# Transposing the attention's probabilities in one VectorE instruction, with ScalarE spreading them into diagonal blocks

### What is the reference?

```python
x = x + attn(cond(x, cond_512), ...)      # the part in question
x = x + ffn(cond2(x, cond_512), ...)      # 8 experts and a shared one
x = x + attn1(cond1(x, cond_512), ...)
x = x + ffn1(cond2_1(x, cond_512), ...)
...
# attn, per batch of 32 tokens and head
scores = q @ k.T / sqrt(64)
p = softmax(scores)                       # 32 x 32
out = p @ v
return out.reshape(b, n, 16 * 64) @ w_out + b_out
```

### What was edited?

VectorE transposes the 32x32 blocks of all four batches in one instruction over 128 partitions into a new tile `prT`. ScalarE then copies the 32 partitions of each batch from `prT` into that batch's columns of `pbd`, four copies at the head of its turn, ahead of the work placed there for the later phase. TensorE's value products wait for the copies. ScalarE's part of expert unit 4 moves from turn 4 to the end of turn 3, ahead of the copies. The shared area grows by one tile of 512 columns, and the scratch space for dynamic DMA is set to 1024.

```diff
+    prT = arena([P, HEADS, N])
...
-    d_act = Steps(sem("out_act"), "oT")
+    d_act = Steps(sem("out_act"), "spread oT")
...
# TensorE
             if Do:
-                pe.wait_ge(*d_dve.done("probsT", td))
+                pe.wait_ge(*d_act.done("spread", td))
...
# ScalarE, head of the turn
+            if Do:
+
+                sc_.wait_ge(*d_dve.done("probsT", td))
+                wait_if(sc_, d_pe, "pv", td - 1)
+                for b in range(GB):
+                    rows = slice(b * N, (b + 1) * N)
+                    last = nc.scalar.activation(pbd[rows, :, rows], prT[rows, :, :], ACT.Copy)
+                last.then_inc(d_act("spread"), 1)
             mixing(t, "start")
...
# VectorE
                 dve.wait_ge(*c_pool.done("probs", td))
-                wait_if(dve, d_pe, "pv", td - 1)
-                for b in range(GB):
-                    rows = slice(b * N, (b + 1) * N)
-                    last = nc.vector.transpose(pbd[rows, :, rows], pr[rows, :, :])
-                last.then_inc(d_dve("probsT"), 1)
+                wait_if(dve, d_act, "spread", td - 1)
+                nc.vector.transpose(prT[:], pr[:]).then_inc(d_dve("probsT"), 1)
...
# ScalarE, beside the attention
             elif (t, place) == (3, "end"):
-                units.to(4)
+                units.to(5)
...
-    nc = bass.Bass("TRN2", target_bir_lowering=False)
+    nc = bass.Bass("TRN2", target_bir_lowering=False, dynamic_dma_scratch_size=1024)
```

More of the change, by code:

```diff
@@ L644 @@
 SHARED = (START + START_ROWS + 2 * HD + D + 2 * 2 * D + 3 * INNER + PAIRS * D + 5 * AT + (2 + TILES) * P
-          + (3 + 1) * 2 * INNER + (1 + 1 + 2) * PAIRS * P + 3 * HEADS * N + HEADS * P)
+          + (3 + 1) * 2 * INNER + (1 + 1 + 2) * PAIRS * P + 4 * HEADS * N + HEADS * P)
 UNITS_F, UNITS_G = 2 * EX0, 2 * EXPERTS
```

### What does the profiler show before the change?

One profiled execution on the slowest core, in us unless ns is written; L12 is line 12 of the kernel. 1 busy time (PEld: TensorE's weight loads), 2 busy tenths in 40 slices (PEclk: granted clock), 3 DMA queues, 4 the chain that ended last, 5 costly groups with the idle time before them and its releaser, 6 DMA issues.

```text
span 345.7 us, 5403 instructions; the slowest of 8 cores (338.6 to 345.7 us)
## 1 busy us (share of the span) xinstructions
PE 245.2 (71%) x1537; PEld 196.4 (57%) x1537; DVE 225.4 (65%) x499; ACT 126.7 (37%) x272; POOL 106.4 (31%) x107
## 2 busy tenths in 40 slices
PE   1659878988999699999882640064462639699895
PEld 1314546765889588898761640051460537478794
DVE  0119869795754248357659979999979976833431
ACT  1001452335744821441364371024224124236653
POOL 4013232332112022081144642354332432213123
PEclk9999989899999976776997695558596568999998
DMA  7999820000000000000000000000000000000000
GB/s 181 256 295 284 253 108 2 9 3 2 2 0 2 0 1 3 0 0 2 0 0 4 0 0 0 0 1 1 2 1 0 0 1 2 1 1 2 15 2 16
DMA packets 5321, 12.54 MB, mean 36 GB/s; under 512 B 1911, under 2 KB 4125, under 8 KB 4589
## 3 DMA queue, kind: packets, MB, share of 16 engines
q1 hardware_dynamic: 5293, 12.21, 12.4%
HBM read 11.94 MB, written 0.26 MB: 35 GB/s over the span
## 4 chain that ended last, share of the span: by engine, by line
PE 35%; DVE 26%; issue 15%; SPq 9%; DMA 4%; ACT 4%; POOL 4%; DVEq 1%; POOLq 0%; ACTq 0%
PE ps L898 8%; PE ps L914 8%; PE ps L899 7%; SPq L2480 7%; PE ps L973 4%; DMA shared<-x 4%; DVE shared L1911 3%; DVE shared L1978 3%; DVE shared L511 2%; DVE shared L1834 2%; PE ps L318 2%; ACT L1244 2%; PE ps L932 1%; DVE shared L2034 1%; PE ps L1091 1%
## 5 line engine op out<-in xcount | busy, mean ns | idle before, releaser
L1648 DVE TENSOR_TENSOR p_hid<-p_sil,ps 128x256 f32<-128x256 f32 x68 | 27.9, 418 | 55.6 <-ACT p_sil L1244 55.6
L1244 ACT ACTIVATE p_sil<-ps 128x256 f32<-128x256 f32 x68 | 25.5, 384 | 54.7 <-PE ps L899 52.4
L1091 PE MATMUL ps<-shared,w_w 128*128 128x112 f32 x128 | 18.8, 319 | 18.5 <-DVE shared L1919 9.6
L1091 PEld LDWEIGHTS ps<-shared,w_w 128*128 128x128 f32 x128 | 18.3, 233 | 19.6 <-issue 19.6
L914 PEld LDWEIGHTS ps<-w_w,p_hid 128*128 128x128 f32 x144 | 24.9, 222 | 7.3 <-issue 4.8
L914 PE MATMUL ps<-w_w,p_hid 128*128 128x128 f32 x144 | 25.2, 307 | 3.7 <-DVE p_hid L1648 3.7
L1517 POOL TENSOR_TENSOR p_acc<-p_acc,p_scaled 128x256 f32<-128x256 f32 x16 | 12.6, 788 | 48.3 <-ACT p_scaled L1244 48.0
L898 PE MATMUL ps<-p_yT,w_w 128*128 128x256 f32 x72 | 26.9, 461 | 0.0
L230 PE MATMUL ps<-shared 128*128 128x512 f32 x48 | 25.5, 664 | 1.0 <-ACT shared L358 0.8
L899 PE MATMUL ps<-p_yT,w_w 128*128 128x256 f32 x72 | 25.5, 442 | 0.0
L937 PE MATMUL ps<-w_ident,shared 128*128 128x128 f32 x12 | 3.2, 361 | 30.8 <-DVE shared L1852 23.3
(11 more groups left out here) (242 smaller groups left out, 564.6 us busy)
## 6 DMA issues: line engine op xcount, KB each, us to landing
w_w<-w SPq DMA_DIRECT2D x1, 2304.0 KB
w_w_up<-w_up SPq DMA_DIRECT2D x1, 2048.0 KB
shared<-w_qkv SPq DMA_DIRECT2D x1, 1536.0 KB, 8.9
w_w<-w SPq DMA_DIRECT2D x1, 1152.0 KB
late<-early_rows SPq DMA_DIRECT2D x1, 1067.5 KB, 15.6
w_w_dn<-w_dn SPq DMA_DIRECT2D x1, 1024.0 KB
shared<-w_out SPq DMA_DIRECT2D x1, 512.0 KB, 12.9
shared<-start SPq DMA_DIRECT2D x1, 353.0 KB, 3.5
```

What stands on the lines that cost most here:

```text
L1091: last = nc.tensor.matmul(STATES[n][:, h, 0:KK + D1 * D1], blocks[:, n, h].rearrange("p b n -> p (b n)"), U_[:, n, h, :], start=True, stop ...
L1244: return nc.scalar.activation(out_, in_, func, **kw)
L1648: tt(hid[:, u % RING, :], sil[:, u % RING, :], UP_BANK[u % RING][:, CH:2 * CH], ALU.mult).then_inc(mul, 1)
```

### What were the times without the change?

| | us |
|---|---|
| time, median of 3 runs (346.06 to 346.72) | 346.22 |
| span of the profiled execution, slowest core | 345.7 |
| TensorE matmul busy | 245.2 (71%) |
| VectorE busy | 225.4 (65%) |
| ScalarE busy | 126.7 (37%) |
| GpSimd busy | 106.4 (31%) |

### What was predicted before the run?

VectorE's queue, opening each turn with the transposes, and ScalarE's, beside expert units, were taken to alternate as limits. Turn 2's gain against turn 3's and 4's losses summed to about +1.2 us, cut to +0.9: 347.1 us, between 345.0 and 348.5.

### What happened to the run time?

Slower: a run takes 0.82% more time than it did.

The changed kernel takes 349.52 us (median of 6 runs, 347.26 to 349.86), against 346.22 us before (345.75 to 346.96). The ratio is 1.0082, with a 95% interval of 1.0062 to 1.0101: it is slower by 0.8%.

What follows compares the result with a forecast made beforehand.

Steps and rivals of the forecast that it cites:

- One transpose for four, at about 0.7 us: VectorE, each attention turn: one instruction over 128 partitions lasts as long as one of four, relieving 2.1 us per turn.
- Four copies of 32x512 for 2.5 us: Head of ScalarE's turn: four new copies, estimated at 2.5 us per turn from the exponential's 0.63 us over the same columns.
- Turn 2 gains 0.9 us, turn 1's gain in it: Turn 2, transposes on VectorE's chain: of 2.1 us, 0.9 us credited because copies delay the small copy releasing demodulation matmuls.
- Turn 3's table load 0.85 us later than before: Turn 3 on ScalarE: copies hold the engine until 86.0, 0.85 us later than before, though the turn began 0.9 us earlier.
- Turn 4 loses 0.35 us: Turn 4: value products already waited 0.69 us for transposes; the longer chain adds 0.35 us, kept because TensorE is nearly always busy.
- The sum of 1.2 us at the last residual: All attention turns together: the gain and losses sum to about +1.2 us.
- Some of it may be absorbed, so I say +0.9: Whole kernel: part of the +1.2 us sum may be absorbed, so the predicted loss is +0.9 us.

### Why was the prediction wrong?

The prediction was 347.1 us (345.0 to 348.5), slower by 0.9 us. The kernel became slower by 0.8% (ratio 1.0082, 1.0062 to 1.0101), 349.52 us, outside the range. The direction and the place were right, and the size failed, most of all behind the attention.

The main cause of the measured outcome is ScalarE's four copies at the head of turn 3 (the third of the four turns that transpose probabilities), 2.55 us in front of the table load that opens the expert units' silu. With turn 3 alone put back to VectorE's four transposes the kernel took 347.65 us (ratio 1.003), and the mean span of the cores fell from 345.5 to 343.1 us. With turn 2 put back in both, putting turn 3 back too took the time from 349.06 to 346.95 us and the mean span from 345.8 to 343.7 us. With copies on ScalarE that nobody read, turns 2 and 3 took 32.24 us together, as with the change (32.19 to 32.34). With the same blocks written as late by VectorE they took 31.02 to 31.19 us, and with turn 3 put back 30.62 us.

- One transpose for four, at about 0.7 us: right, 0.71 us. All the transposes together went from 11.2 us (16 of 0.702 us) to 2.8 us.
- Four copies of 32x512 for 2.5 us, from the exponential's 0.63 us: right, 2.55 us.
- Turn 2 gains 0.9 us, turn 1's gain in it: too high. The distance between the residuals (the add that ends each tile) shrank by 0.19 us where the clock held, since the value products wait behind the small demodulation copy, which stands behind the four, and start 0.48 us later in the turn than before. The prediction named this path, but let the copies end near 71 us, where its own numbers (68.87 and 2.5) give 71.4 us. On three of eight cores TensorE also fell to the 1.2 GHz level just there and turn 2 lost 1.2 to 1.3 us, a term that the prediction did not have. With turn 2 alone put back no core fell there, but the kernel took 349.06 us, which the runs don't tell from the change's time.
- Turn 3's table load 0.85 us later than before, in spite of a turn begun 0.9 us earlier: nearly right for the load, which came 1.07 us later counted from the first tile's residual (84.49 - 61.06 against 83.87 - 61.51). For the turn itself it makes a loss of about 1.75 us, and 1.12 us was measured. The load did not get dearer, it came later: it lasts 1.28 us before and after. The Trainium skill puts one table load at 1283 ns ("ScalarE activation tables: per-element evaluation and per-set limits", section "What a function is on this engine"), and the trace agrees.
- Turn 4 loses 0.35 us: 0.06 us on that core. With turns 2 and 3 put back it was 0.36 us (12.42 us, against 12.06 with all four put back), so the term was right by itself, and turn 3's delay hid it.
- The sum of 1.2 us at the last residual: right in size on a core whose clock held, and in part by luck. From the first residual to the last the core took 44.47 us, against 43.48 before, a loss of 0.99 us; a gain put 0.7 us too high stands against two losses put 0.6 and 0.3 us too high. On the three cores that fell in turn 2 the loss was 2.2 to 2.3 us.
- "Some of it may be absorbed, so I say +0.9": this is the step that failed. The way from the last residual to the end did not take the delay up but grew: 239.8 us in the median core, against 237.4 before, 238.45 with all four turns put back and 238.3 with turn 3 alone put back, each from one execution. The code there is the same; the granted clock differs (0.82 against 0.84 over 105 to 170 us in a core with the change and one with turn 3 put back), with the first stretch at half clock some 5 us sooner. I had read the stage behind the attention as one that only shifts.

So of the 2.0 to 2.4 us by which turn 3's copies lengthen the mean core, about 1.3 us are there at the last residual (1.55 to 1.57 us in turns 2 and 3, 0.29 us back in turn 4), and the rest, 0.7 to 1.1 us, comes behind it. The copies of turns 1 and 4 add some 1.1 us to the mean core (343.7 us with turns 2 and 3 put back, 342.6 with all four), which no run places, and turn 2's part takes 0.3 to 0.6 us off. The slowest cores alone would not show the growth behind the attention: they differ by 2.1 us at the last residual (106.27 before, 108.36 after) and by 0.4 us behind it.

The first stretch at half clock goes with turn 3's copies: it came within 18 us of the last residual on 24 of 24 cores of three kernels that have ScalarE make them, and on 13 of 38 without, the two cores left out that ran the whole attention at a lowered clock. That the clock makes the way to the end longer is read from these traces and not tested by a run of its own, and why the clock goes with the copies was not found.

### What carries over to other kernels?

Moving work from a busy engine to an idle one is paid by what stands behind it in the new engine's queue, not by that engine's busy share: ScalarE was busy 37% of the time, and the copies still stood in front of the table load that turn 3's expert units waited for. Look for the first instruction behind the insertion that has idle time ahead of it and whose follower is on the chain, and compare that idle time with what is inserted. And where TensorE's clock varies, a delay need not pass unchanged: count the stage behind it by its granted clock before saying that it only shifts.

### What did the runs show of the hardware?

- A ScalarE copy of 32 partitions by 512 columns takes 0.63 us, as much as the exponential over 128 partitions of 512 columns, so the four copies of a quarter of the partitions each cost as much as four such exponentials. VectorE does the same copy in 0.43 us (1.72 us for four).
- A VectorE transpose of 32x32 blocks over 128 partitions of 512 columns takes 0.71 us, as much as one over 32 partitions (0.70 us).
- TensorE's granted clock fell to 0.50 in the middle of the value products on three of eight cores, behind an idle time of 0.98 us, while other cores kept full clock behind the same idle time; those products then took 3.4 instead of 1.97 us.
- Work that ends by 108 us went with the clock from 121 us on: in all 24 core profiles of kernels with the copies on ScalarE in turn 3 the first half-clock slice came within 18 us of the last residual, and in 13 of 38 without. What links the two was not found.
